# High one-hots of the neighbour counts: one operation of 1600 elements over 128 partitions instead of two of 800 over 64 each

### Which function is being tuned?

```python
def _L0_gnn_ref(input_matrix, adjacency_coo_matrix, W, b):
    src, dst = adjacency_coo_matrix[0], adjacency_coo_matrix[1]
    neigh_sum = jax.ops.segment_sum(input_matrix[src], dst, num_segments=N_NODES)
    deg = jax.ops.segment_sum(jnp.ones_like(dst, dtype=input_matrix.dtype), dst, num_segments=N_NODES)
    neigh_mean = neigh_sum / jnp.maximum(deg, 1.0)[:, None]
    h = jnp.concatenate([input_matrix, neigh_mean], axis=-1)
    out = jax.nn.relu(h @ W + b)
    ...
xn = _layernorm(x, axis=-1)
x = x + _L0_gnn_ref(xn, edge_index, ...) + _L0_mix_ref(xn[None], ...)[0]
x = x + _L0_ffn_ref(_layernorm(x, axis=-1)[None], ..., edge_index)[0]
```

### Which lines change?

The high one-hots are made by one comparison over all 128 partitions and all 100 columns. For that, the high part of the second block's sources has 50 (HB) added ahead of the stage, and an empty slot now gets 128 added instead of 64, so that it still meets no column. The two fills with zeros are no longer there, and the semaphore that TensorE waits on counts two operations for each round instead of three.

```diff
-                link(TS(slots[:, :, :], slots[:, :, :], 64.0, None, ALU.mult))
+                link(TS(slots[:, :, :], slots[:, :, :], 128.0, None, ALU.mult))
+                second = slots[:, :, :].rearrange("p (m j) k -> p m j k", j=2)[:, :, 1, :]
+                link(TS(second, second, float(HB), None, ALU.add))
                 link(TT(hi[:, :, :], hi[:, :, :], slots[:, :, :], ALU.add))
...
-                for q in range(2):
-                    nc.vector.memset(ohh[:, q, :, :], 0.0).then_inc(s["hz"], 1)
                 dve.wait_ge(s["iota"], 2)
-                dve.wait_ge(s["hz"], 2)
...
                         one_hot(nc, ohl[:, u, :, :], ids(lot, 0, P), iol[:, :]).then_inc(s["oh"], 1)
-                        for j in range(2):
-                            a, b = j * SLOT, (j + 1) * SLOT
-                            one_hot(nc, ohh[a:b, u, :, j * HB:(j + 1) * HB], ids(hit, a, b), iol[a:b, 0:HB]).then_inc(s["oh"], 1)
+                        one_hot(nc, ohh[:, u, :, :], ids(hit, 0, P), iol[:, 0:2 * HB]).then_inc(s["oh"], 1)
...
-                            hold(pe, s["oh"], (m * (ROUNDS // 2) + (g // 2)) * 3 + 3)
+                            hold(pe, s["oh"], (m * (ROUNDS // 2) + (g // 2)) * 2 + 2)
```

### What does the profiler show before the change?

One profiled execution on the slowest core, in us unless ns is written; L12 is line 12 of the kernel. 1 busy time (PEld: TensorE's weight loads), 2 busy tenths in 40 slices (PEclk: granted clock), 3 DMA queues, 4 the chain that ended last, 5 costly groups with the idle time before them and its releaser, 6 DMA issues. The chain is left out here.

```text
span 3192.5 us, 52306 instructions
## 1 busy us (share of the span) xinstructions
PE 2335.9 (73%) x16355; PEld 1738.3 (54%) x16355; DVE 1948.5 (61%) x4246; ACT 927.4 (29%) x1591; POOL 2078.8 (65%) x2094
## 2 busy tenths in 40 slices
PE   1678863688888888888884996665677766766773
PEld 0344442465665556655563664654556655555663
DVE  4777669788888888888882225514433344443335
ACT  1233320433333333333330112223222233322222
POOL 0124334477777777777775777577777777777773
PEclk7789885799999999999997997587888888888886
DMA  9302320211111111111114221132222222222222
GB/s 239 128 31 78 52 29 12 31 39 39 29 39 40 33 38 28 40 40 34 37 30 118 63 61 26 8 77 37 43 36 44 43 35 43 43 41 37 43 44 36
DMA packets 193359, 155.34 MB, mean 49 GB/s; under 512 B 95662, under 2 KB 167594, under 8 KB 193085
## 3 DMA queue, kind: packets, MB, share of 16 engines
q1 hardware_dynamic: 116253, 102.06, 12.5%
q0 software_dynamic: 67776, 43.36, 8.7%
q10 hardware_dynamic: 9216, 8.58, 0.9%
HBM read 121.69 MB, written 40.20 MB: 51 GB/s over the span
## 5 line engine op out<-in xcount | busy, mean ns | idle before, releaser
L1002 POOL DMA_INDIRECT router_src_sorted<-edge_src,edge_place x768 | 854.0, 1112 | 267.1 <-issue 246.9
L1605 POOL DMA_INDIRECT gather_rows<-router_table,gather_index x800 | 768.3, 960 | 244.6 <-issue 243.6
L1211 PE MATMUL ps_sums<-x_parts,counts 128*128 128x512 f16 x2450 | 632.4, 398 | 1.7 <-DVE sums L1114 1.7
L1638 PE MATMUL ps_hidden<-x1n_cols,w_sb 128*128 128x256 f32 (+1 forms) x1600 | 401.7, 416 | 299.3 <-ACT hidden L1674 293.2
L1638 PEld LDWEIGHTS ps_hidden<-x1n_cols,w_sb 128*128 128x128 f32 x1600 | 335.6, 215 | 361.6 <-ACT hidden L1674 302.3
L1162 ACT CAST counts<-ps_counts 128x800 f16<-128x800 f32 x400 | 329.7, 825 | 505.7 <-PE ps_counts L1199 504.3
L1211 PEld LDWEIGHTS ps_sums<-x_parts,counts 128*128 128x128 f16 x2450 | 313.9, 142 | 153.8 <-issue 33.2
L1725 DVE TENSOR_TENSOR slot_scores<-node_rows,slot_mask 128x328 f32<-128x328 f32 (+1 forms) x25 | 12.4, 496 | 589.0 <-DMA node_rows<-router_rows_sorted,router_starts 589.0
L1199 PE MATMUL ps_counts<-high_onehot,low_onehot 128*128 128x100 bf16 x3200 | 226.1, 217 | 179.6 <-DVE high_onehot L62 176.2
L1653 PE MATMUL ps_expert_out<-w_sb,hidden 128*128 128x256 f32 x1568 | 357.3, 381 | 0.0
L1653 PEld LDWEIGHTS ps_expert_out<-w_sb,hidden 128*128 128x128 f32 x1568 | 299.7, 191 | 51.0
(11 more groups left out here) (299 smaller groups left out, 3719.2 us busy)
## 6 DMA issues: line engine op xcount, KB each, us to landing
dst_low_spread<-router_dst_low SPq DMA_DIRECT2D x128, 256.0 KB
gather_rows<-router_table,gather_index POOLq DMA_INDIRECT x800
router_src_sorted<-edge_src,edge_place POOLq DMA_INDIRECT x768
router_rows_sorted<-gather_rows SPq DMA_DIRECT2D x50, 160.0 KB, 3.6
neighbour_sum<-sums SPq DMA_DIRECT2D x50, 128.0 KB, 3.0
xn_table<-x_rows SPq DMA_DIRECT2D x7, 896.0 KB
x_rows<-x_padded ACTq DMA_DIRECT2D x7, 896.0 KB, 13.7
neigh_rows<-neighbour_sum SPq DMA_DIRECT2D x49, 128.0 KB
```

The lines of the kernel that those rows point to most:

```text
L1002: nc.gpsimd.indirect_dma_start(SL, bass.IndirectOffsetOnAxis(ap=at_, axis=0), what, None, bounds_check=CHUNKS * ROWS - 1, oob_is_err=False ...
L1211: mm = nc.tensor.matmul(pm[:, j, :], at[:, q, :, j * HB + k], xhl[:, k, :], start=k == 0, stop=k == NB - 1)
L1605: nc.gpsimd.indirect_dma_start(row_buf[:, q, j, :], None, TAB, bass.IndirectOffsetOnAxis(ap=ix[:, c, j:j + 1], axis=0)).then_inc(got[q], 16)
L1638: mm = nc.tensor.matmul(phid[:, g % 4, (t % 2) * W * P:(t % 2) * W * P + n], w1s[:, k, t // FT, (t % FT) * P:(t % FT + 1) * P], XT[:, k, m ...
```

### How fast was the old version?

| | |
|---|---|
| time, median of 3 (lowest, highest) | 3188.6 us (3187.03, 3189.3) |
| the profiled execution, its span | 3194.25 us, 3192.5 us |
| busy in the span: TensorE, VectorE, ScalarE, GpSimd | 73%, 61%, 29%, 65% |
| 900 to 1100 us: busy TensorE, VectorE, ScalarE, GpSimd | 167.7, 172.4, 73.7, 152.6 us of 200 |
| granted TensorE clock, 900 to 1100 us | 0.94 |
| low one-hots, 128x2048 | 200 times, mean 1248 ns |
| high one-hots, 64x800 | 400 times, mean 566 ns |
| scatters of the stage | 768 times, mean 1112 ns (median 975), 595.0 to 1699.2 us |
| last operation of VectorE in the stage | ends at 1715.8 us |

### Faster or slower?

Slower: a run takes 1.8% more time than it did.

| | before | after |
|---|---|---|
| time, median | 3188.95 us (4 runs, 3187.03 to 3195.9) | 3246.2 us (4 runs, 3244.59 to 3255.23) |
| ratio to before | | 1.0181, 95% interval 1.0157 to 1.0206 |
| span of the profiled execution | 3192.5 us | 3253.5 us |
| busy VectorE, GpSimd | 1948.5, 2078.8 us | 1895.9, 2145.4 us |
| last operation of VectorE in the stage ends | 1715.8 us | 1711.4 us |

What follows compares the result with a forecast made beforehand. VectorE was taken to set the stage's pace, with GpSimd pacing itself and ending shortly before. 14 us less 5 for longer holds and 1 for the mask, plus something from the tail, gave about 11 us: 3177 us, range 3165 to 3186.

Steps and rivals of the forecast that it cites:

- The single operation takes 0.9 to 0.95 us where the two took 1.19: VectorE, between two low one-hots: 1600 elements in one operation free 0.25 us in each of 200 rounds, 50 us.
- GpSimd paces itself: Stage of 25 node pairs: scatters wait only 2.1 us for VectorE's places; the last ends at 1699.2 us, VectorE at 1715.8.
- 14 us of gain: Stage of 25 node pairs: the 14 us from which the predicted sum starts, before its deductions.
- 14 less 5 less 1: The sum's terms: 14 us, less 5 on GpSimd's end for longer holds, less 1 for the added masking operation.
- something back from the tail: End of GpSimd's scatters: a longer undisturbed tail gives back part of the 5 us; no size of its own.
- The longer operation makes holds longer: GpSimd's scatters meeting VectorE: one 0.95 us operation for two of 0.57 lengthens holds when they happen, 5 us on GpSimd's end.
- The strongest way to the other side: Mean scatter up 45 ns: 768 scatters end 35 us later, kernel 3207 us; slower by over 0.2% had chance 0.08.
- TensorE lets 30 to 45 us of VectorE's gain through: Same stage: TensorE, itself busy 85%, passes on 30 to 45 us of the 50 us that VectorE is freed of.

Runs made afterwards that it cites:

- the five kernels with all scatters: The kernel before, the changed kernel, and the changed one with two operations of 128x800, the long and the short pause; 3188.95 to 3273.02 us.
- the long and the short pause: Changed kernel plus a useless VectorE sum behind each high one-hot, of 256 elements (long, 3208.31 us, ratio 1.0038) or 96 (short, 3273.02 us, 1.0245).

### Why was the prediction wrong?

The prediction was 3177 us, a gain of about 11 us; the kernel took 3246.2 us, 57 us more than before. **The main cause of the slowdown is that GpSimd's 768 scatters of the stage take longer, 922.7 us in place of 854.0, since in VectorE's new rhythm 153 of them, in place of 60, start 0.05 to 0.45 us into a low one-hot and are held until 0.85 us after its end. GpSimd's last scatter ended at 1768.6 us in place of 1699.2, and then set the end of the stage.** With the changed kernel's last 56 scatters of the stage left out, a part of the placing of the router's edges, and nothing else altered, it took 3189.12 us, 0.9977 of the time before.

Point by point:

- *The single operation takes 0.9 to 0.95 us where the two took 1.19.* Right: the next low one-hot starts 0.90 us after it, and VectorE's busy time fell by 52.6 us.
- *GpSimd paces itself, and the sum starts from 14 us of gain.* Right in kind, but the room was smaller. No run shows the 14 us, which were an estimate of mine: the next stage began 12.6 us after GpSimd's last scatter, so the room was 7.8 us and no gain above that was to be had. The sum had another weak term: 14 less 5 less 1 is 8, and the 3 us that make it 11 ("something back from the tail") were worked out from nothing.
- *The longer operation makes holds longer, for which I put 5 us on GpSimd's end.* This is the step that failed: it was 69.3 us. I had seen a scatter of 2.02 us as a low one-hot began, and took such meetings for chance, with a cost that grows with the operation's length. They are not chance. A held scatter ended 0.85 us after the operation did, and the next one started 0.30 us later, 1.15 us after the operation's end, so VectorE's spacing decides where it falls. Before, that was 0.04 us into the next low one-hot, where it goes free (67 scatters); after, 0.33 us into it, where it is held 0.76 us (143 started 0.15 to 0.35 us into one, against 53 before). Holds in low one-hots, which the change leaves as they are, grew from 63.0 to 138.3 us, and those in high ones shrank from 23.0 to 7.6, so the length of the new operation was not what cost. The stronger proof is that with the high one-hots made as two operations of 800 elements over 128 partitions, each 567 ns like the old ones, the kernel stayed as slow (1.0193 of the time before) and the scatters at 1202 ns, that a useless VectorE operation behind each high one-hot, which adds 0.33 us to a round, brought them down to 1136 ns and the kernel from 1.0181 to 1.0038 of the time before, and that a shorter one, which adds 0.17 us, brought them up to 1217 ns and the kernel to 1.0245.
- *The strongest way to the other side was a mean scatter 45 ns longer, 3207 us, in a case given 8% with all slower ones.* The way was the right one; the mean grew by 89 ns, and the price was twice that.
- *TensorE lets 30 to 45 us of VectorE's gain through.* Not reached: VectorE's side ended only 4.4 us sooner. At each of ten loop turns VectorE stood still about 3 us, and again up to 1.1 us a little later, with 61 packets of the instruction queue from 700 to 1650 us in place of 13: 35.9 us of such waits in place of 2.4. Without these stalls, in the kernel with those two operations of 128x800, VectorE ended 20.6 us sooner than before the change. So even then it was less than my 30 to 45 us; how the rest splits between TensorE and ScalarE wasn't taken apart. This miss cost nothing, as GpSimd's end lay behind it.

### What carries over to other kernels?

- When GpSimd issues transfers in a row beside VectorE operations, as here beside one-hots with two SBUF inputs, look whether their meetings follow a pattern and not chance. Replay it over the trace (where does the next scatter start after a release, and what runs there?) before a VectorE operation in the loop gets shorter, longer or moves; here 0.16 us of spacing in each round moved GpSimd's end by 53 us.
- An engine that waits for nothing and ends a little before the stage does is the next limit; take its room from the idle time between its last operation and the next stage in a case where it is last, not from a guess.
- After a change of the number of instructions in a loop, look at the time between the branch and the first instruction of the next turn (here 2.9 us in place of 0.3).

### What did the runs show of the hardware?

- Scatters of GpSimd took 0.97 us, 1.275 us apart, where nothing held them. Those that started over 0.05 us into a VectorE TENSOR_TENSOR with both inputs in SBUF (one-hots and same_low) ended 0.85 us after that operation, or took 0.97 us where less than 0.12 us of it was left, and the others took 0.97 us: put this way, 3761 of 3840 durations in the five kernels with all scatters are met within 0.05 us.
- Of the scatters that started up to 0.05 us into such an operation, in the same five kernels, 65 of 71 were held where the operation before was another with two SBUF inputs and overlapped the start by 0.08 us, and 2 of 211 elsewhere. By operation it was 0 of 124 in low one-hots, 9 of 12 in high ones and 54 of 55 in the comparison of same_low.
- The low one-hots that began with a free scatter took 0.07 us longer, in the kernel before: 1.29 us in the mean (67) against 1.22 (133).
- Of the scatters that started over 0.05 us into looked_up, which has one input in PSUM, 0 of 214 were held in the five kernels, and 3 of 384 in the TENSOR_SCALAR of dst_low_onehot_cols, which has one tensor as input.
- From the end of GpSimd's last scatter to the first of the next stage it was 12.6 us in the changed kernel and 12.9 us in those with two operations of 128x800, the long and the short pause, the four in which that scatter came last.
- 33 us more or less of the same VectorE work moved GpSimd's end by 53 us: 1725.8 us with a useless operation that added 0.33 us to each of 200 rounds, 1778.8 us with one that added 0.17 us.
- Two operations of 64x800 in the kernel before held VectorE 1.19 us, two of 128x800 about 0.97 us (2.11 us from low to low, less 1.14), at 566 and 567 ns each: those with half the data were slower together. Behind a 64x800 one the next began 0.03 us after its end, and behind a 128x800 one 0.08 us before its end; twice these 0.11 us is the difference.
- A loop's branch on VectorE took 0.3 us in the kernel before, and 2.8 to 3.1 us at ten turns in the changed one, whose loop body had 16 instructions fewer.
